# Householder tridiagonalisation: another order of the norm's work, and one scaling on GpSimd

## The edit

The column now lies in a buffer of its own, `J`, in the place of one column of an identity; the row is the matrix product of the column with that buffer, so the square sum comes in the row itself, at the column's place. The operations on the norm stand between the others in a new order; the column's scaling is one operation of GpSimd, `a_gain`. The core of the diff:

```diff
-        AE = sb("AE", [P, T, SPARE + 2])
+        AE = sb("AE", [P, T, SPARE])
...
+        J = G[:].rearrange("p t n -> p (t n)")[:, 0:T * (N + 2)].rearrange("p (t n) -> p t n", t=T)
...
-        def here_a(j):
-
-            return SPARE if j % PK == 0 else N + 2 * (j % PK)
+        def a_of(j, t):
+
+            return J[:, t, N:N + 1] if t == 1 and j < P else J[:, t, j:j + 1]
+
+        def a_cols(j):
+
+            flat = J.rearrange("p t n -> p (t n)")
+            if j < P:
+                return flat[:, j:2 * N + 3:2 * N + 2 - j]
+            return J[:, 1, j:j + 1]
...
+            nc.gpsimd.memset(J[:, :, N:N + 2], 0.0).then_inc(units_ready, 1)
+            nc.gpsimd.tensor_copy(J[:, :, 0:N], I_).then_inc(units_ready, 1)
...
-                nc.gpsimd.tensor_tensor(a_low[odd][:, ts], AE[:, ts, here_a(j)], below[:, ts, lead],
+                nc.gpsimd.tensor_tensor(a_low[odd][:, ts], a_cols(j), below[:, ts, lead],
                                         ALU.mult).then_inc(low_a_ready, 1)
-                if i == 1 and k + 1 < PANELS:
-
-                    nc.gpsimd.tensor_copy(AE[:, :, SPARE + 1:SPARE + 2],
-                                          I_[:, :, c0 + PK + 1:c0 + PK + 2]).then_inc(spare_lead, 1)
+                if j == P - 1:
+
+                    pool.wait_ge(ay_ready, j)
+                    nc.gpsimd.tensor_copy(J[:, 1, N + 1:N + 2], I_[:, 1, P:P + 1]).then_inc(units_ready, 1)
                 pool.wait_ge(y_ready_, n)
                 nc.gpsimd.tensor_tensor(y_low[odd][:, ts], yc[odd][:, 0, ts], below[:, ts, lead],
                                         ALU.mult).then_inc(low_y_ready, 1)
+                pool.wait_ge(rh_ready, n)
+                pool.wait_ge(inb_ready, n)
+                pool.wait_ge(low_a_ready, n)
+                nc.gpsimd.tensor_scalar(a_gain[:, ts], a_low[odd][:, ts], sc[odd][:, 7:8], sc[odd][:, 8:9], ALU.mult,
+                                        ALU.mult).then_inc(gain_ready, 1)
                 pool.wait_ge(v_ready, n)
-                pool.wait_ge(rh_ready, n)
                 nc.gpsimd.tensor_scalar(v_half[odd][:, ts], v_raw[odd][:, ts], sc[odd][:, 7:8], 0.5, ALU.mult,
                                         ALU.mult).then_inc(vh_ready, 1)
...
-                                               bias=AE[:, t, here_a(j):here_a(j) + 1], scale=nb)
+                                               bias=a_of(j, t), scale=nb)
...
-                    ins = nc.tensor.transpose(banks[j % 2][:, t * P:(t + 1) * P],
-                                              AE[:, t, here_a(j):here_a(j) + 1].to_broadcast([P, P]), ident[:])
+                    first, end = (j, P) if t == 0 else (P, N + 1) if t0 == 0 else (j, N)
+                    ins = nc.tensor.matmul(banks[j % 2][:, first:end], a_of(j, t).to_broadcast([P, P]),
+                                           J[:, t, first:end], start=True, stop=True)
...
                 column_as_row(j)
-                if i == 0:
-                    pe.wait_ge(spare_lead, 2 + k)
-                    pairs_in = lambda t: AE[:, t, SPARE:SPARE + 2].rearrange("p (i k) -> p i k", k=2)[:, :, ::-1]
-                    out_g = banks[4 + odd][:, 0:2]
-                else:
+                if i > 0:
                     pe.wait_ge(w_ready, j)
                     pe.wait_ge(vs_ready, j)
-                    if i == 1:
-                        pe.wait_ge(leads_ready, k + 1)
-                    pairs_in = lambda t: swapped(t, i + 1)
-                    out_g = banks[4 + odd][:, 0:2 * (i + 1)]
-                for t in range(t0, T):
-                    ins = nc.tensor.matmul(out_g, AE[:, t, place:place + 1].to_broadcast([P, P]), pairs_in(t),
-                                           start=(t == t0), stop=(t == T - 1))
-                ins.then_inc(g_ready, 1)
-                if i > 0:
+                    for t in range(t0, T):
+                        ins = nc.tensor.matmul(banks[4 + odd][:, 0:2 * i], a_of(j, t).to_broadcast([P, P]),
+                                               swapped(t, i), start=(t == t0), stop=(t == T - 1))
+                    ins.then_inc(g_ready, 1)
                     nc.tensor.matmul(banks[2 + odd][:, 0:2 * i], I_[:, tl, lead:lead + 1].to_broadcast([P, P]),
                                      swapped(tl, i), start=True, stop=True).then_inc(erow_ready, 1)
                 elif k > 0:
                 pe.wait_ge(y_ready_, n)
                 for t in range(t0, T):
-                    ins = nc.tensor.matmul(banks[odd][:, N:N + 2], yc[odd][:, 0, t:t + 1].to_broadcast([P, P]),
-                                           AE[:, t, place:place + 2], start=(t == t0), stop=(t == T - 1))
+                    beside = J[:, 1, N:N + 2] if t == 1 and t0 == 0 else J[:, t, j:j + 2]
+                    ins = nc.tensor.matmul(banks[4 + odd][:, 2 * PK:2 * PK + 2], yc[odd][:, 0, t:t + 1].to_broadcast([P, P]),
+                                           beside, start=(t == t0), stop=(t == T - 1))
...
+            def panel_product(j, t):
+
+                odd, lead = j % 2, j + 1
+                first = j % PK == 0
+                ins = V.tensor_tensor_reduce(out=terms[:, t, lead:N], in0=AE[:, t, lead:N], in1=banks[odd][:, lead:N],
+                                             scale=1.0, scalar=0.0, op0=ALU.mult, op1=ALU.add,
+                                             accum_out=yc[odd][:, 0, t:t + 1] if first else y_part[:, t:t + 1])
...
-                ay, y_lead = (banks[odd][:, N + c:N + c + 1] for c in range(2))
+                ay, y_lead = (banks[4 + odd][:, 2 * PK + c:2 * PK + c + 1] for c in range(2))
                 c_lead = banks[2 + odd][:, 2 * PK:2 * PK + 1]
-                if i > 0:
-                    dve.wait_ge(arow_ready, n)
-                    product_with_panel_start(j, t0, c0)
-                dve.wait_ge(g_ready, n)
-                sigma = banks[4 + odd][:, 2 * i + 1:2 * i + 2]
-                V.tensor_scalar(sc[odd][:, 1:2], sigma, 1e-36, None, ALU.max).then_inc(floor_ready, 1)
-                if i == 0:
-                    reflector(j, lambda place: None)
+                alpha = banks[odd][:, lead:lead + 1]
+                h = H_row[:, j:j + 1]
+                root, floor, half_abs, sign, inv_root, twice = (sc[odd][:, c:c + 1] for c in range(6))
+
+                dve.wait_ge(arow_ready, n)
+                if t0 == 0:
+                    V.tensor_scalar(floor, banks[odd][:, j:j + 1], banks[odd][:, N:N + 1], 1e-36, ALU.add,
+                                    ALU.max).then_inc(floor_ready, 1)
+                else:
+                    V.tensor_scalar(floor, banks[odd][:, j:j + 1], 1e-36, None, ALU.max).then_inc(floor_ready, 1)
+
+                def inverse_root():
+
+                    dve.wait_ge(root_ready, n)
+                    hh.post(V.reciprocal(inv_root, root))
+
+                def both_roots():
+
+                    dve.wait_ge(floor_ready, n)
+                    hh.post(V.scalar_tensor_tensor(out=twice, in0=inv_root, scalar=floor, in1=root, op0=ALU.mult,
+                                                   op1=ALU.add))
+
+                def norm_and_step():
+
+                    hh.post(V.scalar_tensor_tensor(out=h, in0=twice, scalar=half_abs, in1=floor, op0=ALU.mult,
+                                                   op1=ALU.add))
+                    V.tensor_tensor(nb, twice, sign, ALU.mult).then_inc(nb_ready, 1)
+
+                def inverses():
+
+                    hh.wait(at_h)
+                    V.reciprocal(rh, h).then_inc(rh_ready, 1)
+                    dve.wait_ge(nb_ready, n)
+                    V.reciprocal(inb, nb).then_inc(inb_ready, 1)
+
+                if i > 0 and t0 == 0:
+                    panel_product(j, 0)
+                    hh.post(V.tensor_scalar(sign, alpha, 0.0, -0.5, ALU.is_ge, ALU.add))
+                    panel_product(j, 1)
+                    dve.wait_ge(g_ready, j - k)
+                    hh.wait(hh.n)
+                    pairs_product(j, 0)
+                    pairs_product(j, 1)
+                    inverse_root()
+                    at_inverse = hh.n
+                    hh.post(V.tensor_tensor(half_abs, alpha, sign, ALU.mult))
+                    hh.wait(at_inverse)
+                    both_roots()
+                    at_twice = hh.n
+                    dve.wait_ge(erow_ready, j - k)
+                    lead_product(j, 0)
+                    hh.wait(at_twice)
+                    norm_and_step()
+                    at_h = hh.n
+                    lead_product(j, 1)
+                    inverses()
+                elif i > 0:
+                    panel_product(j, 1)
+                    at_parts = hh.n
+                    hh.post(V.tensor_scalar(sign, alpha, 0.0, -0.5, ALU.is_ge, ALU.add))
+                    at_sign = hh.n
+                    inverse_root()
+                    at_inverse = hh.n
+                    hh.wait(at_sign)
```

(164 more changed lines are left out.)

## What the kernel has to compute

```python
deg = jnp.sum(A, axis=0) + jnp.sum(A, axis=1) - jnp.diagonal(A)     # A: 256 x 256
L_norm = d_inv_sqrt[:, None] * (jnp.diag(deg) - A) * d_inv_sqrt[None, :]
_, U = jnp.linalg.eigh(L_norm)                                      # the change acts inside this
agg = jnp.einsum('mn,bnd->bmd', U.T, features)                      # B = 32, N = 256, D = 128
h = jax.nn.relu(agg @ W1 + b1)
out = jnp.einsum('nm,bmd->bnd', U, h @ W2 + b2)
x = _layernorm(x + out)
# then a second block: two graph products, windows of an LSTM, and a layernorm
```

## Baseline

| what | us |
|---|---|
| median of three runs | 2114.86 |
| the profiled execution's own time | 2113.25 |
| its span | 2111.5 |
| TensorE matmul busy | 1474.4 |
| VectorE busy | 1515.7 |
| ScalarE busy | 732.8 |
| GpSimd busy | 192.9 |

### Profiler output for the unedited kernel

How to read it: one execution, slowest core, us unless ns; L and a number is a source line. 1 busy time by engine, 2 the same in 40 slices (tenths; PEclk the granted TensorE clock), 3 DMA queues, 4 the chain that set the end, 5 groups by cost and what they waited for, 6 DMA issues and landing times.

```text
span 2111.5 us, 26747 instructions
## 1 busy us (share of the span) xinstructions
PE 1474.4 (70%) x5344; PEld 1086.6 (51%) x5344; DVE 1515.7 (72%) x9480; ACT 732.8 (35%) x2122; POOL 192.9 (9%) x855
## 2 busy tenths in 40 slices
PE   4777777777877777776722331157759999999994
PEld 4666666666666666666611320044554554645542
DVE  6887887887887888888889999996564353433435
ACT  2333333333333333333322332251125354354444
POOL 2111111111111111212120000000000000000000
PEclk7555555555555555555555555588879999999997
DMA  4000000000000000000000000000000000000002
GB/s 134 1 1 1 1 1 1 1 1 1 1 1 1 1 1 1 1 1 1 1 1 0 1 1 0 1 0 0 0 0 0 0 0 0 0 0 0 0 0 79
DMA packets 13209, 12.60 MB, mean 6 GB/s; under 512 B 624, under 2 KB 10000, under 8 KB 13072
## 3 DMA queue, kind: packets, MB, share of 16 engines
q1 hardware_dynamic: 13072, 11.23, 1.9%
HBM read 7.03 MB, written 4.19 MB: 5 GB/s over the span
## 4 chain that ended last, share of the span: by engine, by line
DVE 52%; PE 37%; issue 6%; ACT 3%; DVEq 1%; POOL 0%; ACTq 0%; POOLq 0%
PE bank L1042 17%; PE bank L836 8%; DVE rowD L1405 3%; DVE wk L1242 3%; PE bank L795 3%; PE bank L1051 3%; DVE AE L1271 2%; DVE sc L1261 2%; DVE q L1419 2%; DVE xst L1199 2%; DVE sc L1168 2%; DVE sc L1225 2%; PE bank L1025 2%; DVE sc L1288 2%; DVE sc L1256 2%
## 5 line engine op out<-in xcount | busy, mean ns | idle before, releaser
L1042 PE MATMUL bank<-G,WihT 128*128 128x256 f32 (+2 forms) x624 | 293.6, 626 | 16.2 <-DVE G L1829 16.2
L795 PE MATMUL bank<-ident,AE 128*128 128x128 f32 x383 | 148.4, 457 | 208.9 <-DVE AE L1271 200.0
L846 PE MATMUL bank<-AE,yc 128*128 128x2 f32 x764 | 203.7, 359 | 29.4 <-DVE yc L1199 13.3
L592 ACT ACTIVATE v_raw<-I_tile,AE,NB 128x1 f32<-128x1 f32 x382 | 133.7, 381 | 237.0 <-DVE NB L1175 237.0
L846 PEld LDWEIGHTS bank<-AE,yc 128*128 128x128 f32 x764 | 181.8, 318 | 64.0 <-DVE yc L1199 43.9
L836 PEld LDWEIGHTS bank<-AE 128*128 128x128 f32 x764 | 182.5, 319 | 58.9 <-DVE AE L1309 58.9
L1042 PEld LDWEIGHTS bank<-G,WihT 128*128 128x128 f32 x624 | 127.7, 207 | 159.2 <-issue 116.7
L836 PE MATMUL bank<-AE 128*128 128x2 f32 (+31 forms) x764 | 198.7, 382 | 8.6
L585 ACT ACTIVATE sc<-sc 128x1 f32<-128x1 f32 x254 | 51.5, 203 | 431.4 <-DVE sc L1225 431.4
L929 PE MATMUL bank<-dx,pair_bf 128*128 128x448 bf16 (+1 forms) x54 | 26.1, 484 | 219.8 <-DVE dx L1371 219.8
L795 PEld LDWEIGHTS bank<-ident,AE 128*128 128x128 f32 x383 | 60.2, 198 | 230.5 <-DVE AE L1271 221.5
(11 more groups left out here) (469 smaller groups left out, 3031.2 us busy)
## 6 DMA issues: line engine op xcount, KB each, us to landing
out_dram<-xs SPq DMA_DIRECT2D x16, 256.0 KB, 3.2
adj_sb<-in_adj_dram SPq DMA_DIRECT2D x1, 256.0 KB, 2.8
b_bc<-in_L_gnn_b_dram SPq DMA_DIRECT2D x2, 64.0 KB, 2.8
W1s<-in_L_gnn_W_dram SPq DMA_DIRECT2D x1, 64.0 KB, 2.5
W2s<-in_L_gnn_W_dram SPq DMA_DIRECT2D x1, 64.0 KB, 2.3
Wg0s<-in_L_gnn_Wg_dram SPq DMA_DIRECT2D x1, 64.0 KB, 2.2
Wg1s<-in_L_gnn_Wg_dram SPq DMA_DIRECT2D x1, 64.0 KB, 1.9
bg_bc<-in_L_gnn_bg_dram SPq DMA_DIRECT2D x1, 64.0 KB, 3.5
```

What stands on the lines that cost most here:

```text
L592: ins = nc.scalar.activation(v_raw[odd][:, t:t + 1], I_[:, t, lead:lead + 1], ACT.Identity, bias=AE[:, t, here_a(j):here_a(j) + 1], scale=nb)
L795: ins = nc.tensor.transpose(banks[j % 2][:, t * P:(t + 1) * P], AE[:, t, here_a(j):here_a(j) + 1].to_broadcast([P, P]), ident[:])
L846: ins = nc.tensor.matmul(banks[odd][:, N:N + 2], yc[odd][:, 0, t:t + 1].to_broadcast([P, P]), AE[:, t, place:place + 2], start=(t == t0), ...
L1042: ins = nc.tensor.matmul(shaped(banks[4 * s + g_][:, :], shape), WT[which][:, 4 * (wd - 1) + g_, :], rhs, start=start, stop=stop)
```

## On the chip

Change in run time: -0.25%.

The kernel after takes 2110.03 us (median of nine runs, 2108.41 to 2111.18) against 2114.86 us for the kernel before, run beside it: a ratio of 0.9975, 95% interval 0.9965 to 0.9986. It is faster by about a quarter of a per cent, where some 65 us had been forecast.

A forecast was written before the change was run, and what follows sets the result against it. Each Householder step was taken as one closed chain from column to next column, late steps newly bound by the pair's second column. 2115 us less 66 (26 early, 40 late) gave about 2050 us, range 2015 to 2095.

The forecast's parts named there:

- The step that failed in the early half: Early steps, start of the pairs' reduction: some 0.2 us later, as the products with the pairs end later.
- 2.03 us follow: Early steps, VectorE from the pairs' reduction's start to the next column: 2.03 us in place of 2.44.
- The row's 1.2 us: Early steps, TensorE's row by two full single-precision products: four passes, 1.2 us for 129 columns, in place of 0.69.
- the end of the products: Early steps, TensorE's products with the pairs: end about 2.0 us after the row began, against 1.86 before.
- a net of 0.2 us a step: Early steps: about 0.2 us saved a step, 26 us over 128 steps.
- the bound: Late steps: the pair's second column comes after the next column and holds back the pairs' products; 3.05 us a step.
- put at 0.6 us: Late steps, TensorE's row: two passes, about 0.6 us against 0.48.
- the size of the gain at the step's end: Late steps: 0.32 us less a step, 40 us over 126 steps.
- one product and the next column: Late steps, after TensorE's 0.59 us for y: only these two are left, in place of seven operations.
- The rival named: Row passes don't overlap weight loads, 0.46 us each: 0.4 us more per early step, 0.15 per late, 2185 us; slower 0.10.

## Review

### Why the prediction was wrong

The forecast was faster by some 65 us, 26 in the early steps (two tiles of rows) and 40 in the late ones (one tile). The kernel became 4.8 us faster: its early steps took 2.5 us more, its late ones 6.6 us less.

**The main cause: what the change gains behind the pairs' reduction is paid back ahead of it.** The pairs' reduction is VectorE's sum over the products with the panel's pairs (v, w); it completes y. In the early steps the payment is a later start: VectorE now waits for the column's row, a full single-precision product with the square sum in it. With the new order and GpSimd's scaling in the early steps alone, and the row and the square sum made as before, the kernel took 2071.0 us against 2113.5, 42.4 us less, and its early half took 553.2 us. The same half took 597.0 us before the change and 599.5 after it. So order and scaling together are worth 44 us there, and the rest of the change costs 46. Some 37 of these are the reduction's later start, about 0.3 us a step; the others lie behind the last reciprocal, and their cause stays open. No run parts the row's length from the square sum's place in the row. In the old order the full-product row alone made the kernel 52.6 us slower, but only 14.7 of them fell on the early steps: there the products with the pairs wait for w anyway. It is the new order that puts the row on the early steps' path. In the late steps the reduction starts 0.57 to 0.69 us later after the column, and 0.68 us less follows it.

**The step that failed in the early half** is the start of the pairs' reduction. The forecast tied it to the end of TensorE's products with the pairs, 0.2 us later than before, and had 2.03 us follow. The row's 1.2 us was well estimated (1.23 measured), and so was the end of the products, 2.0 us after the row began (1.96). But they no longer set the start. Before, VectorE did its products with the panel while TensorE made the pairs' products, so a transposed row of 0.69 us left them in the shadow. After, VectorE waits for the whole row and only then does the floor (the square sum held above 1e-36), the sign and both panel products: in an early step from the timeline 0.99 us (304.71 to 305.70), while the pairs' products end at 305.41. Over all early steps the products end 2.2 us after the column, but the reduction starts 2.62, 2.55, 2.48 and 2.41 us after it, panel by panel, as the panel products get narrower; before, it started at 2.22 us throughout. That is 0.3 us lost, not 0.2. Behind the start 0.28 us less is needed than before, not 0.41. Two misses of about 0.1 us each, and a net of 0.2 us a step became nothing.

**The late half.** The forecast held that the pair's second column (w), which TensorE's products with the pairs need, would become the bound, and that a step would take 3.05 us. w does come later, 0.76 us after the next column in place of 0.13, and those products start on its release and end 1.67 us after the column in place of 1.04 (medians). But the pairs' reduction starts at 1.84, 1.80, 1.75 and 1.71 us, panel by panel, where before it was 1.14 to 1.15. It follows the floor, at 1.08, 1.03, 0.97 and 0.92 us, and while the row is wide the floor waits for it: put at 0.6 us, the row takes 0.78 to 0.80 there. So w can be the bound in the last panel at most. If 1.71 us is what w alone allows, the row costs up to 0.13 us a step beyond it, some 8 us of the late half. That is an estimate from these medians, as no run shortened the one without the other. The median of the ordinary late step falls in the same way, 3.32, 3.27, 3.22 and 3.19 us, while before it stayed at 3.30.

What failed besides is the size of the gain at the step's end. I put 0.32 us a step against a mean of 3.37 us that includes the steps at panel boundaries, while the ordinary step before was 3.30 us. And I held one product and the next column to be all that is left after TensorE's sum for y; by the rows of the kernel after that would be about 0.9 us (0.62 to the product's start and its own 0.28). It took 1.17 us, 0.68 less than before. One part of that end is z_low, the part of the next column that comes from y, which stands in VectorE's queue behind vy, the scalar formed from the sum. It cost little: with z_low first the late half fell from 414.3 to 408.6 us, and then GpSimd's scaling and vy were the last to arrive.

**GpSimd's scaling did not eat the gain.** With the scaling as one operation of VectorE the kernel took 2142.4 us, some 34 more than with it on GpSimd. By the timelines it is rather the larger part of the early gain: of the 0.36 us a step that order and scaling won with the old row, 0.27 lie behind the last reciprocal, where VectorE's two operations for the scaling are gone, and 0.09 ahead of it, where only the order is new.

**The rival named**, that passes of 129 columns would not overlap their weight loads, is out: at 0.46 us each, four passes would take 1.84 us, and two tiles' row took 1.23. Only the direction of the forecast held, and that by the late half alone.

### What to carry to other kernels

In a closed chain between engines, count for each engine the time at which its work may start, not only how long the chain behind one point gets. A faster tail brings nothing when the same edit delays the head, and a product that replaces a transpose to save a later wait can move work from a shadow onto the path. When an edit has several parts, run them apart: here the new order and the scaling without the new row, in the early steps alone, took 42.4 us off where the whole change took 4.8.

### What the runs showed of the hardware

At a granted clock of 0.50 a transpose of single-precision data is cheap beside a product that yields the same row: 0.69 against 1.23 us for two tiles of 128 rows, 0.48 against 0.79 us for one. In the kernel before the row's weight loads are 383 of 183 ns, in the kernel after 766 of 333 ns (medians of the line), from TensorE's page of that line:

```profile
L803 PEld LDWEIGHTS bank<-G x766: 285/333/339, 32.2 to 1058.7; 128*128 128x128 f32 x192
```

```profile
L795 PEld LDWEIGHTS bank<-ident,AE x383: 179/183/232, 32.0 to 1062.7; 128*128 128x128 f32 x192
```

That is 666 ns of loads for a tile's row against 183, though the row of two tiles went only from 0.69 to 1.23 us, as the loads overlap: in the early step shown the four of them lie within 0.93 us. The Trainium skill, FP8 and Floating Point Precision, section TensorE Precision Notes, counts four passes through the array for true single precision. The trace has two records for each product, each nearly twice as long as a transpose's; that fits the count, but no run here shows the four passes one by one.

I had not expected that one operation of 0.29 us on a single column, moved from GpSimd (0.38 us) to VectorE, would cost 34 us over 254 steps: GpSimd's runs beside vy, VectorE's stands ahead of it, and from the last reciprocal to the next column an early step takes 0.96 us in place of 0.80. Nor that TensorE's granted clock stays at 0.50 in the early steps with its matmuls busy for 497 of 603 us, as with 470 of 597 before.
